# Attention with the scores two items ahead, the projections three, and the heads copied by VectorE

## The chip, the cores and the metric

One core of a Trainium2 chip runs the whole program. The metric is device time in microseconds (us) of one execution; lower is better. TensorE has two clock levels, 2.4 and 1.2 GHz; the profile gives the granted clock as a share of the higher.

## The reference

A model of four layers on 4096 rows of 128 values. Each layer normalises, runs an attention and a feed-forward on the result, and adds both to the residual. The layers differ; layer 3's attention, for instance, is

```python
Q, K, V = (proj(Wq, bq), proj(Wk, bk), proj(Wv, bv))        # 16 heads
scores = jnp.einsum('bhqd,bhkd->bhqk', Q, K) * scale
attn = jax.nn.softmax(scores, axis=-1)
out = jnp.einsum('bhqk,bhkd->bhqd', attn, V)
return out.transpose(0, 2, 1, 3).reshape(B, S, D) @ Wo + bo
```

Layers 0 and 1 have 16 heads of 64 (layer 1 is causal), layer 2 has one head of 128 (causal, with biases), layer 3 has 16 heads of 8 (with biases). All of it is float32.

## The kernel before

The program is a chain of stages, each ended by a barrier of all engines. The function `attention` is called for five of them: a0 (layer 0, 8 groups of 2 heads), a1 (layer 1, the same, causal), a2 (layer 2, one head) and layer 3 in two halves, a3 and c3, each with 2 groups of 4 heads that are spread to 32 columns apiece. No caller passes `rotary` or `window`; layer 2's inner network, which takes most of the time between a2 and a3, has a function of its own (`local_layers`) that the change doesn't touch.

A stage walks over items: one item is one group of heads for one batch entry of 256 tokens, so 128 items in a0 and in a1, 16 in a2, and 32 in a3 and in c3. The order of the work on each engine is written out by hand in `item`, once for each engine; engines meet through semaphores only. An item k goes through these steps:

- TensorE projects queries and keys (`project_qk`) and values (`project_v`) into PSUM, and ScalarE (a0, a1) or VectorE with a bias (a2, a3, c3) moves them to SBUF.
- For each head, TensorE makes the scores (`scores`, L486), VectorE the row maxima (`maxima`, L712; L709 where causal), ScalarE the exponentials and their sums (`exps`, L601), and VectorE divides (`normalise_probs`, L718 and L722).
- TensorE transposes the probabilities (`turn`, L494), ScalarE copies them to SBUF (`copy_probs`, L589), and TensorE weighs the values with them (`weigh`, L505 and L506).
- ScalarE copies the heads out of PSUM (`copy_heads`, L607), TensorE multiplies by the output weights (`output`, L514), VectorE adds to the residual (`add_output`, L729).

The steps of different items are interleaved: TensorE's `item` for k turns item k, makes the scores of k + 1, weighs k, projects k + 2, and gives the output of k. Heads go in passes of two. Two PSUM banks hold scores; head j uses bank j % 2, and a head's scores wait until the exponentials (the maxima, where causal) of the head two before it are done. The bank `out_p` holds the weighed heads in one half and the output in the other. In a3 and c3 the queries and keys of heads 0 and 1 lie in SBUF rows 0 to 63, those of heads 2 and 3 in rows 64 to 127 (`rows_of_head`).

Of the kernel before, what the change touches and what calls it, by code (L numbers as in the profile page):

```python
# [27 lines left out]
ALU = mybir.AluOpType  # L28
# [3 lines left out]
P = 128  # L32
# [254 lines left out]
def attention(core, name, w_dram, src_t, res, groups, heads, causal=False, window=False, scale=None,  # L287
              biased=False, rotary=None, layer=0, transfers=None):

    nc, hs, G, NB = core.nc, P // heads, groups, BATCH
    masked = causal or window
    keys = [(0, P), (P - WINDOW, 2 * P)] if window else [(0, P), (0, 2 * P)] if causal else [(0, 2 * P)] * 2
    blocks = [(0, 0), (0, 1), (1, 1)] if masked else [(0, 0), (0, 1), (1, 0), (1, 1)]
    late = P if masked else 0
    halves = min(G, 2)
    w_loads = (G // 2 + 1, max(G // 2, 1))
    ahead = 3 if rotary else 2


    shared = max(64 // hs, 1)
    product_rows = max(hs, 64)

# [8 lines left out]
    if rotary:  # L322
        projected, rows_ready, squares_ready, sums_ready, norms_ready, sin_done, summed, rotated, squares_summed = core.sems(
            name, "projected", "rows_ready", "squares_ready", "sums_ready", "norms_ready", "sin_done", "summed",
            "rotated", "squares_summed")

    with ExitStack() as ctx:
# [14 lines left out]
        if rotary:  # L342
            cos, sin = rotary
            squares, by_sin, rot = (sb(n, [P, 2, 2 * P]) for n in ("squares", "by_sin", "rot"))
            rows, by_cos = ([sb(f"{n}{i}", [P, 2, 2 * P]) for i in range(2)] for n in ("rows", "by_cos"))
            square_sums, norms = sb("square_sums", [P, 8]), sb("norms", [P, 8])
            rows_p = core.banks[2]
        qk_p, v_p = core.banks[0], core.banks[1]
        out_p = core.banks[3]
# [3 lines left out]

# [20 lines left out]
        def buffer(p, j):  # L374

            return (p * heads + j) % 2

        with nc.Block() as block:
# [19 lines left out]
            def _(pool):  # L398
# [5 lines left out]
                def norm_factors(a, p):  # L404
                    both = by_cos[p % 2]
                    pool.wait_ge(sums_ready, a + 1)
                    if began(a):
                        pool.wait_ge(rotated, a)
                    nc.gpsimd.tensor_tensor(norms[:], square_sums[:], core.minus_half[:, 0:8], ALU.pow)\
                        .then_inc(norms_ready, 1)  # L410
                    pool.wait_ge(sin_done, a + 1)
                    nc.gpsimd.tensor_tensor(both[:], both[:], by_sin[:], ALU.add).then_inc(summed, 1)
                    pool.wait_ge(norms_ready, a + 1)
                    pool.wait_ge(summed, a + 1)
                    pool.wait_ge(qk_projected, a)
                    nc.gpsimd.tensor_tensor(rot[:].rearrange("p t (h d) -> p (t h) d", d=hs),
                                            both[:].rearrange("p t (h d) -> p (t h) d", d=hs),
                                            along(norms[:], hs), ALU.mult).then_inc(rotated, 1)

                def start():  # L420
                    load_w(0, 0)
                    if transfers:
                        transfers[0](transferred)
                    if rotary:
                        for a in range(3):
                            norm_factors(a, a)
# [5 lines left out]
                def item(quad, p, buffers, b, gp):  # L432
                    if rotary:
                        norm_factors(quad * 4 + p + 3, p + 3)

                schedule(pool, start, item, group)
# [6 lines left out]
            def _(pe):  # L443
                def project_rows(a, quad, p, wb):
                    pe.wait_ge(x_loaded[p], (quad + 1) * DMA)
                    pe.wait_ge(rows_ready, a)
                    for t in range(2):
                        last = nc.tensor.matmul(rows_p[:, t * 2 * P:(t + 1) * 2 * P], x[p][:, tile_of(t)],
                                                w[wb][:, 0:2 * P], start=True, stop=True)
                    last.then_inc(projected, 1)  # L450

                def project_qk(a, quad, p, wb):
                    if rotary:
                        pe.wait_ge(rotated, a + 1)
                        pe.wait_ge(qk_ready, a)
                        for n in range(2):
                            for t in range(2):
                                last = nc.tensor.transpose(qk_p[:, (2 * n + t) * P:(2 * n + t + 1) * P],
                                                           rot[:, t, tile_of(n)], core.ident[:])
                        last.then_inc(qk_projected, 1)  # L460
                    else:
                        pe.wait_ge(x_loaded[p], (quad + 1) * DMA)
                        pe.wait_ge(qk_ready, a)
                        for n in range(2):
                            last = nc.tensor.matmul(qk_p[:, n * SEQ:(n + 1) * SEQ], w[wb][:, tile_of(n)], x[p][:],  # L465
                                                    start=True, stop=True)
                        last.then_inc(qk_projected, 1)
# [8 lines left out]
                def scores(item_b, p, j, first=False):  # L476
                    if j == 0:
                        pe.wait_ge(qk_ready, item_b + 1)
                    if not first and heads > 1:
                        pe.wait_ge(max_ready if masked else exp_done, item_b * heads + j - 1)  # L480
                    bank = scores_p[buffer(p, j)]
# [9 lines left out]
                def turn(item_b, p, j):  # L491
                    pe.wait_ge(probs_ready, item_b * heads + j + 1)
                    for n, (kt, qt) in enumerate(blocks):
                        last = nc.tensor.transpose(turned_p[buffer(p, j)][:, tile_of(n)], probs[p % 2][j][:, qt, tile_of(kt)],  # L494
                                                   core.ident[:])
                    last.then_inc(probs_turned, 1)

                def weigh(item_c, p, j):
                    if j == 0:
                        pe.wait_ge(v_ready, item_c + 1)  # L500
                        pe.wait_ge(added, item_c + 1)
                    pe.wait_ge(probs_t_ready, item_c * heads + j + 1)
                    of_head = slice(hs * j, hs * (j + 1))
                    pt = probs_t[buffer(p, j)]
                    nc.tensor.matmul(out_p[of_head, 0:SEQ], v[p % 2][:, 0, of_head], pt[:, 0:SEQ], start=True, stop=False)  # L505
                    last = nc.tensor.matmul(out_p[of_head, late:SEQ], v[p % 2][:, 1, of_head], pt[:, SEQ:], start=False,  # L506
                                            stop=True)
                    if j == heads - 1:
                        last.then_inc(heads_done, 1)

                def output(item_c, wb):
                    pe.wait_ge(heads_ready, item_c + 1)
                    for t in range(2):
                        last = nc.tensor.matmul(out_p[:, SEQ + t * P:SEQ + (t + 1) * P], heads_t[:, tile_of(t)],  # L514
                                                w[wb][:, 3 * P:4 * P], start=True, stop=True)
                    last.then_inc(out_ready, 1)

                def start():
                    pe.wait_ge(w_loaded[0], DMA)
                    if rotary:  # L520
                        project_rows(0, 0, 0, 0)
                        project_rows(1, 0, 1, 0)
# [3 lines left out]
                    if rotary:  # L526
                        project_rows(2, 0, 2, 0)
                    for j in range(heads):
                        scores(0, 0, j, first=j < 2)


                def item(quad, p, buffers, b, gp):
                    k, now = quad * 4 + p, buffers[0]
                    if now != buffers[ahead] and now == buffers[ahead - 1]:
                        loads = gp + 1 if buffers[ahead] else gp + 2
                        pe.wait_ge(w_loaded[buffers[ahead]], loads * DMA)
                    if rotary:
                        project_rows(k + 3, quad + (p + 3) // 4, (p + 3) % 4, buffers[3])
                    for pass_ in range(0, heads, 2):
                        pass_heads = range(pass_, min(pass_ + 2, heads))  # L540
                        for j in pass_heads:
                            turn(k, p, j)
                        for j in pass_heads:
                            scores(k + 1, p + 1, j)
                        for j in pass_heads:
                            weigh(k, p, j)
# [2044 lines left out]
```

## Time and profile before

| | |
|---|---|
| median of three runs | 6607.73 us (6604.6 to 6609.12) |
| span of the profiled execution | 6601.2 us |
| a0, first to last matmul | 74 to 810 us, 128 items |
| a1 | 1024 to 1686 us, 128 items |
| a2 | 2085 to 2161 us, 16 items |
| a3 and c3 | 5776 to 6106 us and 6246 to 6572 us, 32 items each |
| TensorE, VectorE, ScalarE, GpSimd busy | 90%, 73%, 62%, 43% of the span |

The profiled execution's time is known by its span, from the first to the last instruction; the runs' times hold some 6.5 us more that lie around it. PE is TensorE (PEld its weight loads), DVE VectorE, ACT ScalarE. In the rows, all names of a0 to a3 begin with `a_` and those of c3 with `c_`; `bank` is PSUM. The busy shares mix stages with different limits, so what the change is worth is read from the attention stages alone.

### The profile page before, as it was taken

To read this page: it belongs to the slowest core of one execution; us is meant where nothing else is said; L and a number is where in the kernel's file an instruction comes from. 1 tells how busy PE (TensorE), PEld (TensorE's weight loads), DVE (VectorE), ACT (ScalarE), POOL (GpSimd) and SP (SyncE) were. 2 spreads that over 40 slices of the span, in tenths; PEclk is the share of its full clock that TensorE was granted. 3 is DMA by queue.
4 is the path that set the end of the run, shared out by engine and by line. 5 is a ranking of instruction groups with operands and counts; after the bars stand their busy time and mean duration, and the time that the engine had idled before them with its cause. 6 is when DMAs were issued, how large, how long until landed. Compare 5 with 4: busy or idle time off the path is not lost. (4 is left out here: it accounts for less than half of the span.)

```text
span 6601.2 us, 218185 instructions
## 1 busy us (share of the span) xinstructions
PE 5949.6 (90%) x78558; PEld 4221.8 (64%) x78558; DVE 4789.0 (73%) x13795; ACT 4065.0 (62%) x10042; POOL 2856.5 (43%) x2915
## 2 busy tenths in 40 slices
PE   6999987888998899999999999999999999599898
PEld 4666665666665566666666666666666666477675
DVE  4555535555665788888888888888888888478287
ACT  4777645777323566666666666666666666366365
POOL 0000010000000577777777777777777777230120
PEclk9999988999999999999999999999999999699899
DMA  1000000000001343343334334333433433010310
GB/s 35 27 27 26 22 29 28 29 29 29 13 10 45 86 107 98 85 118 91 94 94 108 97 86 118 91 94 92 111 96 87 118 91 95 25 40 15 97 34 23
DMA packets 297443, 435.36 MB, mean 66 GB/s; under 512 B 56750, under 2 KB 139966, under 8 KB 296318
## 3 DMA queue, kind: packets, MB, share of 16 engines
q1 hardware_dynamic: 280958, 405.64, 23.3%
q0 software_dynamic: 7936, 24.28, 1.2%
q10 hardware_dynamic: 8448, 4.20, 0.2%
q8 instruction: 51, 0.84, 0.1%
q14 instruction: 50, 0.41, 0.0%
HBM read 256.81 MB, written 111.28 MB: 56 GB/s over the span
## 5 line engine op out<-in xcount | busy, mean ns | idle before, releaser
L1000 POOL TENSOR_TENSOR l_rot<-l_rot,l_by_sin 128x512 f32<-128x512 f32 x768 | 961.5, 1273 | 126.4 <-DVE l_by_sin L1406 126.4
L1007 POOL TENSOR_TENSOR l_rot<-l_rot,l_norms 128x512 f32<-128x512 f32 x768 | 786.3, 1055 | 454.9 <-DVE l_norms L1427 454.9
L1072 PE MATMUL bank<-w_w,l_x 128*128 (+1 forms) x1536 | 811.0, 637 | 86.7 <-issue 56.5
L1402 DVE TENSOR_TENSOR l_rot<-bank,l_cos 128x512 f32<-128x512 f32 x768 | 519.9, 677 | 350.3 <-ACT l_squares L1267 349.0
L402 POOL DMA_DIRECT2D a_w<-in_a x23 | 13.1, 568 | 1478.0 <-PE bank L514 1354.9
L1285 ACT ACTIVATE l_probs<-l_probs 128x512 f32<-128x512 f32 x384 | 241.1, 628 | 587.8 <-POOL l_probs L1014 587.8
L601 ACT ACTIVATE a_probs<-bank,a_neg_max 128x256 f32<-128x256 f32 x780 | 362.5, 475 | 270.8 <-DVE a_neg_max L712 270.8
L1267 ACT ACTIVATE l_squares<-bank 128x512 f32<-128x512 f32 x768 | 458.5, 597 | 108.1 <-PE bank L1072 97.9
L1406 DVE TENSOR_TENSOR l_by_sin<-bank,l_sin 128x512 f32<-128x512 f32 x768 | 522.8, 681 | 0.9 <-POOL l_rot L1000 0.9
L1087 PE MATMUL bank<-ident,l_rot 128*128 128x128 f32 x3072 | 467.7, 281 | 52.0 <-ACT l_probs_t L1290 24.1
L494 PE MATMUL bank<-ident,a_probs 128*128 128x128 f32 x2352 | 372.3, 281 | 148.9 <-DVE a_probs L722 148.9
L1279 ACT ACTIVATE l_qk<-bank 128x512 f32<-128x512 f32 x768 | 448.6, 597 | 91.5 <-PE bank L1087 89.5
L1020 POOL TENSOR_TENSOR l_probs<-l_probs,l_inverse 128x512 f32<-128x512 f32 x384 | 409.6, 1087 | 210.5 <-DVE l_inverse L1446 210.5
L1072 PEld LDWEIGHTS bank<-w_w,l_x 128*128 128x128 f32 x1536 | 248.8, 191 | 374.8 <-issue 369.6
L1411 DVE TENSOR_REDUCE l_square_sums<-l_squares 128x8 f32<-128x512 f32 x768 | 487.3, 676 | 0.0
L1087 PEld LDWEIGHTS bank<-ident,l_rot 128*128 128x128 f32 x3072 | 329.3, 140 | 190.8 <-ACT l_qk L1279 72.2
L712 DVE TENSOR_REDUCE a_neg_max<-bank 128x1 f32<-128x256 f32 x780 | 282.9, 418 | 224.0 <-PE bank L486 215.9
L589 ACT ACTIVATE a_probs_t<-bank 128x512 f32<-128x512 f32 (+1 forms) x656 | 362.6, 565 | 122.8 <-PE bank L494 122.8
L486 PE MATMUL bank<-a_qk 64*128 64x256 f32 (+2 forms) x2660 | 421.9, 382 | 4.2 <-DVE a_qk L664 3.5
L1014 POOL TENSOR_TENSOR l_probs<-l_probs,l_best 128x512 f32<-128x512 f32 x384 | 396.4, 1042 | 43.9 <-DVE l_best L1439 42.2
L465 PE MATMUL bank<-a_x,a_w 128*128 128x256 f32 x1248 | 358.3, 411 | 61.8 <-DMA a_w<-in_a 60.8
L1141 PEld LDWEIGHTS bank<-w_w,l_heads_t 128*128 128x128 f32 x3104 | 356.6, 193 | 84.8 <-issue 84.6
(267 smaller groups left out, 13957.0 us busy)
## 6 DMA issues: line engine op xcount, KB each, us to landing
l_v<-l_values SPq DMA_DIRECT2D x768, 256.0 KB, 4.8
l_values<-l_v_rows SPq DMA_DIRECT2D x192, 512.0 KB, 2.8
a_x<-normed_t SPq DMA_DIRECT2D x320, 128.0 KB, 2.0
l_stage_rows<-inner SPq DMA_DIRECT2D x98, 128.0 KB, 4.5
w_w<-in_w SPq DMA_DIRECT2D x6, 2048.0 KB, 10.3
l_shifted_half<-inner SPq DMA_DIRECT2D x98, 63.5 KB
f_w<-in_f SPq DMA_DIRECT2D x9, 514.5 KB, 3.3
a_w<-in_a POOLq DMA_DIRECT2D x18, 256.0 KB, 2.9
```

The lines of the kernel that those rows point to most:

```text
L486: last = nc.tensor.matmul(bank[:, t * SEQ + k0:t * SEQ + k1], queries, qk[p % 2][rows_of_head, keys_at + k0:keys_at + k1], start=True, sto ...
L1000: nc.gpsimd.tensor_tensor(rot[s][n][:], rot[s][n][:], by_sin[n % 2][:], ALU.add).then_inc(summed, 1)
L1007: nc.gpsimd.tensor_tensor(mine, mine, along(norms[s][:, 8 * n:8 * n + 8], HD), ALU.mult)\
L1014: nc.gpsimd.tensor_tensor(mine, mine, along(best[:, e, :], HD), ALU.subtract).then_inc(shifted, 1)
L1020: nc.gpsimd.tensor_tensor(mine, mine, along(inverse[:, e, :], HD), ALU.mult).then_inc(probs_ready, 1)
L1072: nc.tensor.matmul(rows_p[i][:], x[:, tile_of(i)], layer_w(layer, quad * QUAD, QUAD), start=True, stop=True).then_inc(rows_filled, 1)
L1087: last = nc.tensor.transpose(t_p[i][:, tile_of(n)], rot[s][2 * a + i][:, tile_of(n)], core.ident[:])
L1267: nc.scalar.activation(squares[i][:], rows_p[i][:], ACT.Square).then_inc(squared, 1)
L1279: nc.scalar.activation(qk[o][:, :, 2 * a:2 * a + 2, W + i * P:W + (i + 1) * P], t_p[i][:].rearrange("p (n h s) -> p n h s", n=2, h=2), ACT ...
L1402: nc.vector.tensor_tensor(rot[s][2 * a + i][:], rows_p[i][:], cos[:, i, :], ALU.mult)
L1406: nc.vector.tensor_tensor(dst, src[:, :, ::-1, :], table, ALU.mult).then_inc(sin_done, 1)
L1411: nc.vector.tensor_reduce(square_sums[:, 8 * n:8 * n + 8], squares[i][:].rearrange("p (h d) -> p h d", d=HD), AX, ALU.add)\
```

## The change

The parts for `rotary` and `window`, which no caller used, are deleted. In what is left:

- `scores` and the softmax steps run two items ahead of `turn` instead of one; the start of a stage makes the scores of two items.
- `project_qk` runs three items ahead instead of two; `project_v` stays at two.
- `output` writes to bank 2; the heads have bank 3 to themselves. The wait for the last `add_output` moves from `weigh` to `output`.
- `copy_heads` moves from ScalarE to VectorE, after the maxima of the last pass. In a2, a3 and c3 `biased_qk` follows it there, ahead of that pass's divisions.
- Heads go in the order n // 2 + n % 2 * (heads // 2): 0, 1 for two heads and 0, 2, 1, 3 for four.

```diff
+    order = [n // 2 + n % 2 * (heads // 2) for n in range(heads)]
+    passes = [list(enumerate(order))[n:n + 2] for n in range(0, heads, 2)]
...
-        qk_p, v_p = core.banks[0], core.banks[1]
-        out_p = core.banks[3]
+        qk_p, v_p, out_p, heads_p = core.banks[0], core.banks[1], core.banks[2], core.banks[3]
...
                 def output(item_c, wb):
                     pe.wait_ge(heads_ready, item_c + 1)
+                    pe.wait_ge(added, item_c + 1)
...
-                    for j in range(heads):
-                        scores(0, 0, j, first=j < 2)
-
+                    for n, j in enumerate(order):
+                        scores(0, 0, n, j, first=n < 2)
+                    project_qk(2, 0, 2, 0)
+                    for n, j in enumerate(order):
+                        scores(1, 1, n, j)
...
+                    for pass_heads in passes:
+                        for n, j in pass_heads:
+                            turn(k, p, n, j)
+                        for n, j in pass_heads:
+                            scores(k + 2, p + 2, n, j)
+                        for n, j in pass_heads:
+                            weigh(k, p, n, j)
+
+                    project_qk(k + 3, quad + (p + 3) // 4, (p + 3) % 4, buffers[3])
+                    project_v(k + 2, (p + 2) % 4, buffers[2])
                     output(k, now)
...
+                    for pass_heads in passes:
+                        for n, j in pass_heads:
+                            copy_probs(k, p, n)
+                        for n, j in pass_heads:
+                            exps(k + 2, p + 2, n, j)
                     if not biased:
-                        copy_qk(k + 2, p)
+                        copy_qk(k + 3, p + 3)
                         copy_v(k + 2, p, k + 1)
...
+                def copy_heads(item_c):
+                    dve.wait_ge(heads_done, item_c + 1)
+                    nc.vector.tensor_copy(heads_t[:], heads_p[:, 0:SEQ]).then_inc(heads_ready, 1)
...
+                    for a in range(2):
+                        for n, j in enumerate(order):
+                            maxima(a, a, n, j)
+                            normalise_probs(a, a, n, j)
+                        if biased and a == 0:
+                            biased_qk(2, 2, 0)
...
+                    for pass_heads in passes:
+                        for n, j in pass_heads:
+                            maxima(k + 2, p + 2, n, j)
+                        if pass_heads is passes[-1]:
+                            copy_heads(k)
+                            if biased:
+                                biased_qk(k + 3, p + 3, buffers[3])
+                        for n, j in pass_heads:
+                            normalise_probs(k + 2, p + 2, n, j)
                     if biased:
-                        if heads == 1:
-                            biased_qk(k + 2, p, buffers[2])
-                        dve.wait_ge(heads_done, k + 1)
                         biased_v(k + 2, p, buffers[2])
                     add_output(k, b)
```

On VectorE, one item of a stage with four heads (a3, c3) was written in this order: L712 are the maxima of a head, L718 and L722 its division, L662 and L664 `biased_qk`, L670 `biased_v`, L729 the addition.

```order
1523 L712 TENSOR_REDUCE a_neg_max<-bank 128x1 x2
1524 L700 REGISTER_ALU
1525 L712 TENSOR_REDUCE a_neg_max<-bank 128x1 x2
1526 L718 RECIPROCAL a_inverse<-a_sums 128x2
1527 L722 TENSOR_SCALAR a_probs_2<-a_probs_2,a_inverse 128x256 x2
1528 L659 REGISTER_ALU
1529 L662 TENSOR_SCALAR a_qk<-bank,a_w,scale_of_every_other 128x256 x2
1530 L664 TENSOR_SCALAR a_qk<-bank,a_w 128x256
1531 L718 RECIPROCAL a_inverse<-a_sums 128x2
1532 L722 TENSOR_SCALAR a_probs_3<-a_probs_3,a_inverse 128x256 x2
1533 L670 TENSOR_TENSOR a_v<-bank,a_w 128x256
```

The same second pass on VectorE in the changed kernel, where L571 are the maxima, L577 and L581 a division, L587 the new `copy_heads`, L548 and L550 `biased_qk`, and L556 `biased_v`:

```order
1618 L571 TENSOR_REDUCE a_neg_max<-bank 128x1 x2
1619 L560 REGISTER_ALU
1620 L571 TENSOR_REDUCE a_neg_max<-bank 128x1 x2
1621 L586 REGISTER_ALU
1622 L587 COPY a_heads_t<-bank 128x256
1623 L545 REGISTER_ALU
1624 L548 TENSOR_SCALAR a_qk<-bank,a_w,scale_of_every_other 128x256 x2
1625 L550 TENSOR_SCALAR a_qk<-bank,a_w 128x256
1626 L577 RECIPROCAL a_inverse<-a_sums 128x2
1627 L581 TENSOR_SCALAR a_probs_1<-a_probs_1,a_inverse 128x256 x2
1628 L577 RECIPROCAL a_inverse<-a_sums 128x2
1629 L581 TENSOR_SCALAR a_probs_3<-a_probs_3,a_inverse 128x256 x2
```

The copy has come in, and `biased_qk` stood between the two divisions of the pass and now stands ahead of both.

On TensorE, the end of one item of four heads and its last pass before: L494 is `turn`, L486 `scores` (those in one row follow each other without a wait), L505 and L506 `weigh`, L465 and L472 the projections, L514 `output`.

```order
1105 L494 MATMUL bank<-ident,a_probs_2 128x128 x4
1106 L492 REGISTER_ALU
1107 L494 MATMUL bank<-ident,a_probs_3 128x128 x4
1108 L480 REGISTER_ALU
1109 L486 MATMUL bank<-a_qk 128x256 x2
1110 L480 REGISTER_ALU
1111 L486 MATMUL bank<-a_qk 128x256 x2
1112 L505 MATMUL bank<-a_probs_t,a_v 32x256
...
1116 L462 ISA
1117 L465 MATMUL bank<-a_x,a_w 128x256 x2
1118 L472 MATMUL bank<-a_w,a_x 128x128 x2
1119 L514 MATMUL bank<-a_w,a_heads_t 128x128 x2
```

And the same place in the changed kernel (L431 `turn`, L423 `scores`, L441 `weigh`, L402 and L409 the projections, L451 `output`):

```order
1127 L431 MATMUL bank<-ident,a_probs_1 128x128 x4
1128 L429 REGISTER_ALU
1129 L431 MATMUL bank<-ident,a_probs_3 128x128 x4
1130 L417 REGISTER_ALU
1131 L423 MATMUL bank<-a_qk 128x256 x2
1132 L417 REGISTER_ALU
1133 L423 MATMUL bank<-a_qk 128x256 x2
1134 L441 MATMUL bank<-a_probs_t,a_v 32x256
...
1138 L399 ISA
1139 L402 MATMUL bank<-a_x,a_w 128x256 x2
1140 L409 MATMUL bank<-a_w,a_x 128x128 x2
1141 L451 MATMUL bank<-a_w,a_heads_t 128x128 x2
```

The kinds of row and their order are the same; what moved is which heads make a pass (1 and 3 instead of 2 and 3), and which items the rows belong to (scores of k + 2, queries and keys of k + 3).

## Rows read from the trace of the kernel before

**Rows 1.** Stretches inside a0, a1 and c3: engines' busy us, TensorE clock, DMA.

```profile
200.00:750.00 550.00, 500.17 (x3504) 365.31 (x3504) 322.23 (x1070) 400.09 (x1363) 3.28 (x6) 1.00 0.08 26
1100.00:1650.00 550.00, 487.63 (x3682) 363.93 (x3681) 320.73 (x1841) 412.32 (x1520) 3.75 (x7) 1.00 0.09 29
6273.00:6563.00 290.00, 290.00 (x1800) 211.23 (x1799) 243.41 (x750) 189.07 (x630) 36.12 (x39) 1.00 0.08 25
```

**Rows 2.** Waits, a0 from 200 to 750: total us, times, longest us.

```profile
PE bank L494 <- DVE a_probs L722: 49.8, 98, 0.5
```

**Rows 3.** Timeline of TensorE in a0: start us, us, operation, idle before.

```profile
92.92 1.04 PE L494 MATMUL bank<-ident,a_probs 128*128 128x128 f32 x8
93.89 1.14 PE L486 MATMUL bank<-a_qk 64*128 64x256 f32 x8
94.96 0.66 PE L505 MATMUL bank<-a_probs_t,a_v 128*64 128x256 f32 x4
...
97.39 0.61 PE L514 MATMUL bank<-a_w,a_heads_t 128*128 128x128 f32 x4
97.84 0.60 PE L494 MATMUL bank<-ident,a_probs 128*128 128x128 f32 x4
...
804.09 0.60 PE L494 MATMUL bank<-ident,a_probs 128*128 128x128 f32 x4
```

**Rows 4.** Timeline of TensorE at the start of a1.

```profile
1041.31 0.82 PE L494 MATMUL bank<-ident,a_probs 128*128 128x128 f32 x6
...
1045.59 0.49 PE L494 MATMUL bank<-ident,a_probs 128*128 128x128 f32 x3
...
1050.67 0.49 PE L494 MATMUL bank<-ident,a_probs 128*128 128x128 f32 x3
```

**Rows 5.** Timeline of TensorE in one item of c3.

```profile
6401.59 1.99 PE L486 MATMUL bank<-c_qk 64*128 64x256 f32 x8
6403.51 0.63 PE L505 MATMUL bank<-c_probs_t,c_v 128*32 128x256 f32 x4
...
6404.50 1.13 PE L465 MATMUL bank<-c_x,c_w 128*128 128x256 f32 x4
...
6407.33 1.99 PE L486 MATMUL bank<-c_qk 64*128 64x256 f32 x8
```

**Rows 6.** Timeline of VectorE and ScalarE in c3: item 1, one item, the last.

```profile
6273.00 0.76 DVE L712 TENSOR_REDUCE c_neg_max<-bank 128x1 f32<-128x256 f32 x2
...
6399.60 0.47 ACT L601 ACTIVATE c_probs<-bank,c_neg_max 128x256 f32<-128x256 f32 x1 [1.20 <-DVE c_neg_max L712]
6400.66 0.17 DVE L718 RECIPROCAL c_inverse<-c_sums 128x2 f32<-128x2 f32 x1 [0.22 <-ACT c_probs L601]
...
6401.57 0.17 DVE L718 RECIPROCAL c_inverse<-c_sums 128x2 f32<-128x2 f32 x1
...
6405.67 1.00 DVE L662 TENSOR_SCALAR c_qk<-bank,c_w,scale_of_every_other 128x256 f32<-128x256 f32 x2 [0.26 <-PE bank L465]
...
6406.97 0.16 DVE L718 RECIPROCAL c_inverse<-c_sums 128x2 f32<-128x2 f32 x1
...
6408.49 1.62 DVE L712 TENSOR_REDUCE c_neg_max<-bank 128x1 f32<-128x256 f32 x4
...
6409.28 0.47 ACT L601 ACTIVATE c_probs<-bank,c_neg_max 128x256 f32<-128x256 f32 x1 [1.20 <-DVE c_neg_max L712]
...
6563.34 1.62 DVE L712 TENSOR_REDUCE c_neg_max<-bank 128x1 f32<-128x256 f32 x4
```

**Rows 7.** Groups of VectorE, 30 to 70 us, with shapes: busy us, mean ns.

```profile
L2290 DVE COPY r_value<-bank 128x256 f32<-128x256 f32 x1 | 0.4, 425 | 16.4 <-PE bank L2217 16.4
```

**Rows 8.** Timeline of TensorE's weight loads in a2.

```profile
2123.16 0.52 PEld L486 LDWEIGHTS bank<-a_qk 128*128 128x128 f32 x4 [0.48 <-DVE a_qk L664]
...
2127.41 0.52 PEld L486 LDWEIGHTS bank<-a_qk 128*128 128x128 f32 x4 [0.47 <-DVE a_qk L664]
```

**Rows 9.** Timeline of VectorE at the start of c3.

```profile
6249.98 0.76 DVE L712 TENSOR_REDUCE c_neg_max<-bank 128x1 f32<-128x256 f32 x2 [0.70 <-PE bank L486]
...
6260.44 0.76 DVE L712 TENSOR_REDUCE c_neg_max<-bank 128x1 f32<-128x256 f32 x2
```

**Rows 10.** The page's DMA issues: count, KB each, us from issue to landing.

```profile
a_x<-normed_t SPq DMA_DIRECT2D x320, 128.0 KB, 2.0
```

More of the change, by code:

```diff
@@ L321, in attention @@
     (transferred,) = core.sems(name, "transferred")
[L322 to L325, printed above, removed]
     with ExitStack() as ctx:
@@ L430, in group @@
                     load_w(g + 1, 1 - half)
[L432 to L436, printed above, removed]
+                schedule(pool, start, lambda *a: None, group)
                 for buffer in range(2):
@@ L443, in _, with project_qk @@
             def _(pe):
-                def project_rows(a, quad, p, wb):
+                def project_qk(a, quad, p, wb):
                     pe.wait_ge(x_loaded[p], (quad + 1) * DMA)
[L446 to L467, printed above, removed]
+                    pe.wait_ge(qk_ready, a)
+                    for n in range(2):
+                        last = nc.tensor.matmul(qk_p[:, n * SEQ:(n + 1) * SEQ], w[wb][:, tile_of(n)], x[p][:],
+                                                start=True, stop=True)
+                    last.then_inc(qk_projected, 1)
                 def project_v(a, p, wb):
@@ L474, in project_v, with scores @@
                     last.then_inc(v_projected, 1)
-                def scores(item_b, p, j, first=False):
-                    if j == 0:
+                def scores(item_b, p, n, j, first=False):
+                    if n == 0:
                         pe.wait_ge(qk_ready, item_b + 1)
                     if not first and heads > 1:
-                        pe.wait_ge(max_ready if masked else exp_done, item_b * heads + j - 1)
-                    bank = scores_p[buffer(p, j)]
+                        pe.wait_ge(max_ready if causal else exp_done, item_b * heads + n - 1)
+                    bank = scores_p[buffer(p, n)]
                     rows_of_head = slice(product_rows * (j // shared), product_rows * (j // shared + 1))
@@ L525, in start @@
                         project_v(a, a, 0)
-                    if rotary:
-                        project_rows(2, 0, 2, 0)
-                    for j in range(heads):
-                        scores(0, 0, j, first=j < 2)
+                    for n, j in enumerate(order):
[3 more added lines that the diff above has]
+                        scores(1, 1, n, j)
                 def item(quad, p, buffers, b, gp):
                     k, now = quad * 4 + p, buffers[0]
[L534 to L546, printed above, removed]
-                    if rotary:
-                        project_v(k + 2, (p + 2) % 4, buffers[2])
-                    project_qk(k + 2, quad + (p + 2) // 4, (p + 2) % 4, buffers[2])
-                    if not rotary:
-                        project_v(k + 2, (p + 2) % 4, buffers[2])
+                    if now != buffers[3] and now == buffers[2]:
+                        loads = gp + 1 if buffers[3] else gp + 2
+                        pe.wait_ge(w_loaded[buffers[3]], loads * DMA)
+                    for pass_heads in passes:
[7 more added lines that the diff above has]
+                    project_v(k + 2, (p + 2) % 4, buffers[2])
                     output(k, now)
@@ L651, in _ @@
             def _(dve):
-                if window:
-                    for p in range(2):
-                        for j in range(heads):
-                            nc.vector.memset(probs[p % 2][j][:, 1, 0:P - WINDOW], 0.0)
                 def biased_qk(a, p, wb):
@@ L733, in start @@
                     dve.sem_inc(added, 1)
[L734 to L739 removed]
+                    if biased:
+                        for a in range(2):
                             biased_qk(a, a, 0)
                             biased_v(a, a, 0)
[L742 to L744 removed]
+                    for a in range(2):
+                        for n, j in enumerate(order):
+                            maxima(a, a, n, j)
+                            normalise_probs(a, a, n, j)
+                        if biased and a == 0:
+                            biased_qk(2, 2, 0)
```

209 lines of the change are left out of this document (46 added, 163 removed).

## The prediction

> **What bounds the kernel now.** I read the busy time by stretch first, to see which engine fills which stage, then the waits, then the timeline of single items. In c3 TensorE is busy for all of 290 us [rows 1]; from item to item the first maxima stand 9.678 us apart (6273.00 to 6563.34 in 30 items) [rows 6]. a3 runs the same lines at the same sizes. In a0 TensorE is busy for 500 of 550 us [rows 1], and once an item it waits, at the second `turn`, for a division: 49.8 us in 98 waits [rows 2]. From item 2 to item 127 an item takes (804.09 - 97.84) / 125 = 5.65 us [rows 3]. That is a chain and not a full engine: scores of k + 1, maxima, exponentials, division, and then the next item's `turn` needs the result.
>
> The start of a0 shows what an item costs without that wait. Item 1 found its probabilities ready: its transposes begin at 92.92, those of item 2 at 97.84, so 4.92 us [rows 3]. In a1 the same place gives 1045.59 - 1041.31 = 4.28 us, against 5.08 us for the next item [rows 4], in which the wait is back.
>
> **The change part by part.**
>
> *Scores two items ahead, a0 and a1.* The division of item k now ends about an item before its `turn`, so this wait goes, and TensorE's own 4.92 and 4.28 us remain. Nothing else in the loop reaches them: per item ScalarE is busy 400.09 / 550 x 5.65 = 4.11 us and VectorE 3.31 us in a0, and 3.81 and 2.96 us in a1 at 5.08 us an item [rows 1]; the copy of the heads leaves the first and comes to the second. I take the full difference for 127 intervals each: a0 127 x 0.73 = 92.7 us, a1 127 x 0.80 = 101.6 us. Bounds: no gain where another wait takes over, and these sums where none does.
>
> *The copy of the heads on VectorE.* No row shows a copy at this place; the nearest is a copy of 128x256 from PSUM by the same engine, 0.425 us [rows 7]. It stands behind four maxima. Maxima begin 1.16 us after the scores (6407.33 to 6408.49) and take 1.62 us at most [rows 5, 6], so the copy is through 1.16 + 1.62 + 0.43 = 3.2 us after the scores began; `output` is issued 97.39 - 93.89 = 3.50 us after them [rows 3]. It is hidden by `weigh` and the projections. If that cover were gone, each 0.1 us would cost 25 us over 255 items. Zero to 0.43 us an item is the bound; I take zero. In a1 both sides shrink. Queued behind it on VectorE are the divisions of k + 2, which are not needed for an item and a half.
>
> *The output's own bank.* `weigh` no longer waits for the last addition, `output` does, half an item later: nothing either way: an addition ends about half a microsecond ahead of the next maxima (6408.49) [rows 6], a whole item before either wait.
>
> *Queries and keys three items ahead.* x is loaded after the values of the item four before it are projected; the distance to its use shrinks from four items to three, still over 12 us against 2.0 us to land [rows 10]. Weights are fetched an item after a group begins and used a dozen later. SP's queue keeps its order. Cost zero.
>
> *Heads 0 and 2 in a pass, a3 and c3.* Before, both heads' scores in a pass read rows 0 to 63 (or both 64 to 127): 6401.59 to 6403.51, 1.92 us [rows 5]. In a0, where the two heads lie in different rows, as many matmuls of the same shape take 1.07 us [rows 3]. So a pass should save up to 0.85 us of TensorE, 1.70 us an item, and TensorE's own work would fall from 9.68 to 7.98 us. But then VectorE sets the pace, and I follow its new order from the first maxima (time 0):
>
> - the first exponentials start at 0.79 (6408.49 to 6409.28) and are done 1.06 later (6399.60 to 6400.66) [rows 6]: 1.85;
> - the second pass's scores wait for just those, since they use the same banks, and the second head's for the other exponentials 0.91 later, so the two no longer run side by side there: 1.92 us [rows 5]: 3.77;
> - `weigh` 0.99 us (6403.51 to 6404.50) [rows 5]: 4.76;
> - `project_qk`, and `biased_qk` starts 1.17 us after it (6404.50 to 6405.67) [rows 5, 6]: 5.93. VectorE finished the copy at about 5.4 and stands still;
> - behind it: from `biased_qk` to the next item's maxima it was 2.82 us with one division (6405.67 to 6408.49); now two follow, 0.91 more (6400.66 to 6401.57) [rows 6]: 9.66.
>
> So an item takes 9.66 us, as before 9.68: the TensorE time that the order saves turns into waits, because `biased_qk` now stands ahead of both divisions. I take 0 for 62 intervals. Bounds: VectorE's work, 243.41 / 290 x 9.678 = 8.12 us [rows 1], plus the copy, 8.55 us; and the chain with the copy inside it, 10.1 us.
>
> The Trainium skill's page "TensorE: Matmul & The Clock Gate" (Part 3: Packing small matmuls) states that matmuls in different row groups run concurrently. The trace agrees (1.07 against 1.92 us). By that rule alone a3 and c3 would gain 109 us and the kernel end near 6327 us; the chain gives none of it.
>
> *a2.* Its chain runs through `biased_qk`: 4.25 us an item, with 0.48 us of idle weight loading for it [rows 8]. With queries and keys an item further ahead this goes: 15 x 0.48 = 7 us, between 0 and twice that.
>
> *The longer start.* Two items' softmax now run head after head before the loop. In c3 four heads take 6260.44 - 6249.98 = 10.46 us, 2.6 us a head [rows 9]. In a3 and c3 VectorE is what the loop waits for, so the second item costs all of it, plus a `biased_qk` of 1.3 us (6405.67 to 6406.97) [rows 6]: 11.8 us each, 23.6. In a0 and a1 the two heads cost at most 5.2 us, and TensorE fills about half with the first item: 2.5 each, 1 in a2. Sum 29.6 us (bounds 24 to 36).
>
> **Sum.** - 92.7 - 101.6 - 7 + 0 + 29.6 = -171.7 us. The span of 6601.2 becomes 6429.5; the median of the runs lies 6.5 us above the span, so 6436 us.
>
> **The rivals.**
>
> *A: a0 and a1 find another wait.* The likeliest is the copy: 0.3 us of slack in a0 by my sum, and if `output` is late by 0.38 us half the gain is lost: 97 us, 6533 us. For it: on ScalarE the copy stood behind one head's exponentials, on VectorE it stands behind all four maxima of the pass. Against: `weigh` starts 1.07 us after the scores and takes about a microsecond [rows 3, 5], so the heads are there 0.7 us before the maxima end and nothing but the maxima holds the copy. 10%.
>
> *B: a3 and c3 gain.* If the stall ahead of `biased_qk` (0.5 us) vanishes, 64 x 0.55 = 35 us: 6401 us; at VectorE's floor of 8.55 us, 64 x 1.1 = 72 us: 6364 us. For it: the 1.07 us of a0's pairs. Against: the wait of the second pass for the exponentials. 9%. The whole saving of TensorE, 64 x 1.70 = 109 us, would come only if VectorE's 8.55 us were no floor: 6327 us, 1%. That case is the Trainium skill's rule of the page named above, with nothing else binding.
>
> *C: a3 and c3 lose.* If the copy waits for `weigh` and pushes `biased_qk`, 0.43 us an item, 28 us: 6464 us. 15%.
>
> *D: slower, by the clock.* In a3 and c3 TensorE now stands still for some 1.7 of 9.7 us, where it was never idle. If its granted clock falls to 1.2 GHz there, scores, `weigh` and projection in the chain above take 4 us more: 64 x 4 = 256 us, 6692 us. It decides from 172 / 64 = 2.7 us an item on. Against: in a0 it stands still half a microsecond in each 5.65 us and the clock is granted at 1.00 [rows 1]. 3%.
>
> *E: the change doesn't take the wait away,* and only the start is paid: 6637 us. 2%.
>
> **How the numbers follow.** The forecast has 60%, with a range of its own from 6415 to 6460 (the start's bounds, 0.2 us an item in a3 and c3, 0.05 in a0 and a1). With C and the near end of B, 6395 to 6490 holds 8 in 10. Faster than before by over 0.2% (13 us, about what a measurement here can tell from no change): the forecast, A, B and C, 0.94 after a little for the unforeseen; slower, D and E, 0.04; between, 0.02.
>
> **What would show it.** Right: in a0 and a1 TensorE busy throughout, items at 4.92 and 4.28 us, no wait of `turn` for a division; in c3 first-pass scores at 1.07 us, second-pass ones near 1.9 us waiting for exponentials, VectorE waiting for the projection ahead of `biased_qk`, items near 9.7 us; 22 us from the first maxima of c3 to the loop. Wrong: `output` waiting for the copy, a c3 item under 9.3 or over 10 us, or a clock under 1.00 there.

## The result, and the profile after

| | median of the runs | lowest to highest | runs |
|---|---|---|---|
| before | 6607.04 us | 6604.60 to 6609.12 | 4 |
| after | 6416.67 us | 6410.55 to 6422.43 | 4 |

The ratio is 0.9717, with a 95% interval from 0.9706 to 0.9729. The forecast was 6436 us, 19 us too high; its range, 6415 to 6460, held the time by 1.7 us. The profiled execution of after took 6410.55 us, with a span of 6408.9: some 1.7 us, and not 6.5, lie around a span, here and in the runs below. So before's profiled execution was some 5 us faster than the median of its runs, and after's was 6.1 us faster; the forecast's step of 6.5 us from span to median came out near only because both were.

This table sets the two traces side by side. A stage reaches from the first start to the last end of its own lines on TensorE, VectorE and ScalarE; an item is the median distance of `output`'s matmuls. (Before's c3 has its first matmul at 6242 us, not at 6246.)

| stage | before, us | after, us | difference | forecast | item before, after |
|---|---|---|---|---|---|
| a0 | 736.99 | 648.42 | -88.6 | -90.2 | 5.649, 4.917 |
| a1 | 663.31 | 571.98 | -91.3 | -99.1 | 5.080, 4.277 |
| a2 | 81.11 | 74.12 | -7.0 | -6 | 4.250, 3.647 |
| a3 | 330.58 | 333.73 | +3.2 | +11.8 | 9.678, 9.400 |
| c3 | 335.49 | 338.38 | +2.9 | +11.8 | 9.678, 9.400 |
| all else | 4453.7 | 4442.3 | -11.4 | 0 | |
| span | 6601.2 | 6408.9 | -192.3 | -171.7 | |

"All else" runs the same code in both. It took 4442.3 to 4448.9 us in the eleven traces that hold the changed attention (after and ten of the runs below), and 4452.7 and 4453.7 us in the two that don't (before and before_copy_vector). So part of the 11.4 us is spread from trace to trace; whether the change has a hand in the rest is not shown.

Stretches inside a0, a1 and c3 of after, with the columns of [rows 1]:

```profile
200.00:650.00 450.00, 450.00 (x3298) 344.33 (x3296) 333.07 (x1098) 340.26 (x1187) 3.28 (x6) 1.00 0.09 30
1100.00:1220.00 120.00, 120.00 (x955) 94.58 (x954) 92.62 (x505) 96.06 (x367) 0.54 (x1) 1.00 0.10 33
6085.00:6375.00 290.00, 275.56 (x1852) 192.72 (x1852) 249.21 (x804) 182.55 (x617) 30.55 (x33) 1.00 0.08 24
```

TensorE now has no idle time in a0 and a1; in c3, where it had none before, it has 14 us. One item of a0 on TensorE:

```profile
238.39 0.61 PE L451 MATMUL bank<-a_w,a_heads_t 128*128 128x128 f32 x4
238.84 1.04 PE L431 MATMUL bank<-ident,a_probs 128*128 128x128 f32 x8
239.80 1.14 PE L423 MATMUL bank<-a_qk 64*128 64x256 f32 x8
...
243.75 1.04 PE L431 MATMUL bank<-ident,a_probs 128*128 128x128 f32 x8
```

From `turn` to `turn` it is 4.91 us, all eight transposes stand in one row, and the wait of [rows 2] is gone. One item of c3, TensorE and then VectorE:

```profile
6200.13 1.14 PE L423 MATMUL bank<-c_qk 64*128 64x256 f32 x8
6201.20 0.63 PE L441 MATMUL bank<-c_probs_t,c_v 128*32 128x256 f32 x4
...
6203.75 2.04 PE L423 MATMUL bank<-c_qk 64*128 64x256 f32 x8 [0.46 <-ACT c_probs L513]
6205.71 0.63 PE L441 MATMUL bank<-c_probs_t,c_v 128*32 128x256 f32 x4
...
6206.71 1.13 PE L402 MATMUL bank<-c_x,c_w 128*128 128x256 f32 x4
```

```profile
6201.89 1.41 DVE L571 TENSOR_REDUCE c_neg_max<-bank 128x1 f32<-128x256 f32 x4
...
6206.83 0.42 DVE L587 COPY c_heads_t<-bank 128x256 f32<-128x256 f32 x1
6207.88 0.99 DVE L548 TENSOR_SCALAR c_qk<-bank,c_w,scale_of_every_other 128x256 f32<-128x256 f32 x2 [0.62 <-PE bank L402]
...
6209.18 0.15 DVE L577 RECIPROCAL c_inverse<-c_sums 128x2 f32<-128x2 f32 x1
...
6209.90 0.16 DVE L577 RECIPROCAL c_inverse<-c_sums 128x2 f32<-128x2 f32 x1
...
6210.63 0.42 DVE L556 TENSOR_TENSOR c_v<-bank,c_w 128x256 f32<-128x256 f32 x1
...
6211.29 1.08 DVE L571 TENSOR_REDUCE c_neg_max<-bank 128x1 f32<-128x256 f32 x3
```

The first pass's scores take 1.07 us (6200.13 to `weigh` at 6201.20), the second's 1.96 us behind a wait for exponentials, and VectorE stands still for 0.62 us ahead of `biased_qk`, with both divisions behind it: the places that the forecast named. Only the end of the chain is shorter.

In a1 items take 4.277 us, but at three places, 32 items apart, two items take 10.6 to 12.1 us together in place of 8.55, 7.6 us in all. The waits of VectorE in a1, from 955 to 1500 (total us, times, longest us):

```profile
DVE a_waited L563 <- issue: 7.9, 3, 2.7
```

The timeline of VectorE and TensorE at the first of them:

```profile
1088.61 0.06 DVE L563 MEMSET a_waited<- 128x1 f32 x1 [2.67 <-issue]
...
1090.25 0.71 PE L451 MATMUL bank<-a_w,a_heads_t 128*128 128x128 f32 x4 [1.39 <-DVE a_heads_t L587]
```

And the queue that carries instructions, 955 to 1500 (packets, MB, share of the DMA engines), and then within this one stop, 1085.95 to 1088.61:

```profile
q14 instruction: 20, 0.16, 0.1%
```

```profile
q14 instruction: 1, 0.01, 0.8%
```

VectorE stops for 2.67 us though the scores it needs are there (TensorE made them at 1085.62 to 1086.48), so the copy and `output` are late. Every 32 items the outermost loop jumps back to its start, just ahead of each stop, and one packet of this queue starts within each.

### The profile page after: what moved, and what is told of

Read it like the earlier page. It is cut to its first block and busy times, and to the rows that moved or that the text cites. A ratio compares the mean times of both kernels' runs of the same rounds, so it can differ in the third digit from the quotient of the medians.

```text
span 6408.9 us, 219169 instructions
## 1 busy us (share of the span) xinstructions
PE 5863.1 (91%) x78630; PEld 4183.0 (65%) x78630; DVE 4898.2 (76%) x14213; ACT 3958.4 (62%) x9762; POOL 2856.7 (45%) x2915
## 5 line engine op out<-in xcount | busy, mean ns | idle before, releaser
L423 PE MATMUL bank<-a_qk 64*128 64x256 f32 (+2 forms) x2696 | 408.1, 385 | 25.5 <-ACT a_probs L513 22.6
L402 PE MATMUL bank<-a_x,a_w 128*128 128x256 f32 x1264 | 364.4, 412 | 61.6 <-DMA a_w<-in_a 60.7
L581 DVE TENSOR_SCALAR a_probs<-a_probs,a_inverse 128x256 f32<-128x256 f32 (+1 forms) x1348 | 397.9, 338 | 23.7
L978 PE MATMUL bank<-l_probs_t,l_v 64*64 64x32 f32 x24576 | 399.0, 220 | 0.4 <-issue 0.4
L978 PEld LDWEIGHTS bank<-l_probs_t,l_v 64*64 64x64 f32 x24576 | 377.6, 135 | 33.3 <-issue 33.3
## 6 DMA issues: line engine op xcount, KB each, us to landing
w_w<-in_w SPq DMA_DIRECT2D x6, 2048.0 KB, 10.5
```

Source lines behind the costliest of these rows:

```text
L423: last = nc.tensor.matmul(bank[:, t * SEQ + k0:t * SEQ + k1], queries, qk[p % 2][rows_of_head, keys_at + k0:keys_at + k1], start=True, sto ...
L978: ins = nc.tensor.matmul(s_p[i][HD * e:HD * (e + 1), at:at + W], v[keys, j, head * HD:(head + 1) * HD], probs_t[e][keys, at:at + W], start ...
```

## The experiments

All ratios are to the kernel before, timed beside each (its medians there were 6600.9 to 6603.2 us). Differences of a few us between runs are read from the lengths of the stages in the traces.

**heads_in_order**: the pairs undone.

```
-    order = [n // 2 + n % 2 * (heads // 2) for n in range(heads)]
+    order = list(range(heads))
```

> The changed kernel with its heads in the order 0, 1, 2, 3; a3 and c3 alone are touched. My theory (the chain through VectorE and the exponentials sets an item of a3 and c3 at 9.40 us): the scores of the first pass take 1.92 us in place of 1.07, but they end 0.7 us before VectorE comes to them (6201.20 to 6201.89), so the first maxima hardly move; what stands behind them on TensorE moves by 0.85 us, of which 0.51 us is a wait for the exponentials ahead of the second pass's scores. The rest, some 0.35 us, reaches the chain: 62 x 0.35 = 22 us, about 6439 us, item 9.75 us. Rival (the pairs are worth their whole TensorE time): 0.85 us an item, 53 us, about 6470 us. Rival (the pairs are worth nothing): 6417 us.

6436.73 us, ratio 0.9746 [0.9732, 0.9759]; an item of a3 and c3 takes 9.678 us. The windows of c3:

```profile
6120.00:6390.00 270.00, 270.00 (x1674) 196.09 (x1673) 227.58 (x727) 165.60 (x559) 14.84 (x17) 1.00 0.07 20
```

TensorE is full again, as in [rows 1], so the pairs are worth 9.678 - 9.400 = 0.278 us an item here, 17 us, of the 0.85 that they free: VectorE's chain keeps the rest. My size was near, for a slightly wrong reason: TensorE's fullness and no later chain sets 9.678.

**bias_between**: `biased_qk` between the last two divisions.

```
-                            if biased:
+                            if biased and heads == 1:
                                 biased_qk(k + 3, p + 3, buffers[3])
                         for n, j in pass_heads:
+                            if biased and heads > 1 and n == heads - 1:
+                                biased_qk(k + 3, p + 3, buffers[3])
                             normalise_probs(k + 2, p + 2, n, j)
```

> The changed kernel with the biased queries and keys of a3 and c3 between the two divisions of the last pass, where they stood before the change, in place of ahead of both. My theory (the chain of an item is maxima, exponentials, second scores, weighing, projection, biased queries and keys, and behind them everything that VectorE still has to do): one division, 0.72 us, moves from behind the biased queries and keys into the 0.62 us in which VectorE waits for the projection. An item falls from 9.40 to about 8.8 us, 62 x 0.6 = 37 us, about 6380 us; TensorE's work of 9.68 less 0.85, 8.83 us, is the floor. Rival (the division has to wait for the exponentials of the second pass and pushes the biased queries and keys): nothing gained, 6417 us or up to 20 us more.

6381.20 us, 0.9663 [0.9649, 0.9676]; items of 8.815 us. The windows of c3, and VectorE there:

```profile
6100.00:6350.00 250.00, 250.00 (x1702) 177.22 (x1700) 229.92 (x738) 167.81 (x569) 12.30 (x14) 1.00 0.07 21
```

```profile
6207.67 0.17 DVE L577 RECIPROCAL c_inverse<-c_sums 128x2 f32<-128x2 f32 x1
6207.87 0.61 DVE L581 TENSOR_SCALAR c_probs<-c_probs,c_inverse 128x256 f32<-128x256 f32 x2
6208.40 0.99 DVE L548 TENSOR_SCALAR c_qk<-bank,c_w,scale_of_every_other 128x256 f32<-128x256 f32 x2
```

A division fills the stall, no wait is left ahead of `biased_qk`, and TensorE is full at 8.82 us. So the chain had been the bound, and this wait was the part of it that could be filled.

**old_for_four_heads**: a3 and c3 with the attention of before.

```
-            attention(core, "a3", t["a3"], xn_t, res, ...
+            attention_before(core, "a3", t["a3"], xn_t, res, ...
```

> The changed kernel for a0, a1 and a2, and the kernel before's attention for a3 and c3. My theory (a3 and c3 gain 62 x 0.28 = 17 us in the loop and lose 24 us in the longer start): the two stages get shorter by about 6 us together, so about 6411 us, and all of the change's gain is a0's, a1's and a2's. Rival (the look ahead and the pairs pay in a3 and c3 too): 6434 us or more.

6412.09 us, 0.9712 [0.9699, 0.9725]; a3 and c3 take 331.25 and 336.11 us, 4.8 us less than in after. All of the change's gain is that of a0, a1 and a2.

**old_with_pairs**: the same, with the pairs alone.

```
+                    h = order[j]
-                    rows_of_head = slice(product_rows * (j // shared), product_rows * (j // shared + 1))
+                    rows_of_head = slice(product_rows * (h // shared), product_rows * (h // shared + 1))
...
-                    of_head = slice(hs * j, hs * (j + 1))
+                    of_head = slice(hs * order[j], hs * (order[j] + 1))
```

> As old_for_four_heads (the attention of before in a3 and c3, of the changed kernel elsewhere), with the heads of a3 and c3 in the order 0, 2, 1, 3 as the one addition: scores one item ahead, biased queries and keys between the divisions, the copy on ScalarE. My theory (before, TensorE's 9.68 us were the bound and the softmax chain had room; the pairs take 0.85 us of it where two heads' scores really run side by side, and the item ahead is not needed): item 8.83 us if one pass pairs, 62 x 0.85 = 53 us under 6412: about 6360 us; 8.0 to 8.5 us and down to 6340 if both passes pair, VectorE's own 8.12 us being the floor. Rival (the pairs pay only with scores two items ahead, because the division then is in the way): item 9.4 to 9.68 us, 6395 to 6412 us.

6355.98 us, 0.9625 [0.9612, 0.9639]; items of 8.818 us. The pairs alone bring 56 us, and looking further ahead adds nothing to the item. My theory of one bound, a full TensorE, is not shown, though: from 6060 to 6310 TensorE is busy for 245.45 of 250 us here, and for all of 250 in bias_between. The items are equally long, but here the softmax on VectorE and ScalarE may set them; no run tells these apart. The second item's softmax at the start costs a3 316.41 - 304.11 = 12.3 us and c3 319.80 - 308.22 = 11.6 us (bias_between less this kernel, whose items are alike).

**copy_on_scalar**: the heads' copy back on ScalarE, ahead of the last exponentials.

```
-                            copy_heads(k)
...
+                            if heads > 1 and n == heads - 1:
+                                copy_heads(k)
                             exps(k + 2, p + 2, n, j)
```

> The changed kernel with the copy of the heads back on ScalarE, ahead of the exponentials of the last head of a pass; the rest is as changed. My theory (the copy is hidden on either engine, and TensorE alone paces a0 and a1): items of a0 at 4.92 us, of a1 at 4.28 us, of a3 and c3 at 9.40 us; the only thing that can go is the 2.67 us in which VectorE stands still at three places of a1, each 32 items apart, if these belong to the length of VectorE's code in the loop: 7.6 us less, about 6409 us; without that, 6417 us. Rival (the copy on VectorE is part of the gain): a0 and a1 lose up to 0.36 us an item, 255 x 0.36 = 92 us, about 6509 us.

6438.35 us, 0.9752 [0.9738, 0.9765]: a miss. a0 keeps 4.919 us, but an item of a1 takes 4.426 us. TensorE and ScalarE there:

```profile
1184.80 0.93 PE L423 MATMUL bank<-a_qk 64*128 64x128 f32 x8
...
1189.23 0.39 PE L423 MATMUL bank<-a_qk 64*128 64x128 f32 x2
```

```profile
1186.44 0.40 ACT L517 ACTIVATE a_probs<-a_probs,a_neg_max 128x128 f32<-128x128 f32 x1 [0.74 <-DVE a_neg_max L576]
...
1187.33 0.36 ACT L506 ACTIVATE a_heads_t<-bank 128x256 f32<-128x256 f32 x1
...
1188.73 0.37 ACT L490 ACTIVATE a_qk<-bank 128x256 f32<-128x256 f32 x1
```

I read a ring here, a chain that ends where the next item's begins: scores at 1184.80, exponentials from 1186.44, copy, queries and keys ready at 1189.10, the next scores at 1189.23: 4.43 us. Without the copy's 0.26 us it would be 4.17, under TensorE's 4.28. After bears this out: scores at 1187.52, queries and keys ready at 1191.55, and the next scores only 0.25 us later, at 1191.80, in place of 0.13 us. The ring is read from starts alone, since the profile counts TensorE as busy here for 129.73 of 130 us (1100 to 1230). The copy's move is worth 18 us in a1 (590.1 against 572.0 us). The stop at the loop's end is now ScalarE's, 1.60 us.

**before_copy_vector**: before, with this copy on VectorE as the one change.

```
-                            if heads > 1 and j == heads - 1:
-                                copy_heads(k)
                             exps(k + 1, p + 1, j)
...
+                        if pass_heads[-1] == heads - 1:
+                            copy_heads(k)
```

> The kernel before with the copy of the heads on VectorE, behind the maxima of the last pass and ahead of the divisions, as its only change; scores stay one item ahead. In a0 and a1 of before ScalarE makes this copy between the exponentials of the two heads (0.36 us, 0.26 from start to start). My theory (the wait of TensorE for the division is a chain in which those exponentials stand): a0 and a1 get shorter by 0.26 us an item, 254 x 0.26 = 66 us: about 6540 us, items of a0 at 5.39 and of a1 at 4.82 us; a3 and c3 unchanged, since TensorE is their bound. Rival (only looking further ahead shortens a0 and a1): 6607 us. Rival (the copy on VectorE pushes the division by as much as ScalarE gains): 6600 us.

6539.62 us, 0.9907 [0.9891, 0.9922]; items of 5.378 and 4.815 us. TensorE's wait of [rows 2], in the same stretch of a0:

```profile
PE bank L494 <- DVE a_probs L714: 25.0, 103, 0.2
```

It halves, from 0.5 to 0.24 us an item. The exponentials stand in the chain that TensorE waited for, and over a third of the gain in a0 and a1 (67.5 of 185.9 us) can be had without looking further ahead.

**two_more_copies**: how far the copy is from the path.

```
+                    for i in range(2):
+                        nc.vector.tensor_copy(spare[i][:], heads_p[:, 0:SEQ])
                     nc.vector.tensor_copy(heads_t[:], heads_p[:, 0:SEQ]).then_inc(heads_ready, 1)
```

> The changed kernel with two more copies of the heads ahead of the one that counts, written to tiles that nothing reads: it measures how far the copy is from the path. In the changed kernel's a0 the copy ends at 237.79 and the output's matmuls start at 238.39, 0.60 us later; in a1 1083.84 and 1084.42. Two more copies take about 0.7 us, VectorE's pitch for such operations being 0.33 to 0.36 us. My theory (0.5 us of slack, then every item late by what is over): about 0.2 us x 255 = 50 us in a0 and a1, some 6 us in a3 and c3, where VectorE stands still for 0.62 us an item behind the copy: about 6470 us, items of a0 near 5.1. Rival (0.3 us of slack, as the prediction's sum has it): 0.4 us x 255 = 102 us and more, about 6520 us. Rival (an output that is late for some tenths costs nothing, since the chain has an item of slack): a0 and a1 unchanged, 6417 to 6425 us.

6478.32 us, 0.9812 [0.9796, 0.9827]; items of 5.145 and 4.518 us, 0.23 and 0.24 more; a3 and c3 unchanged. The two copies add 0.67 us (the third begins at 302.74, the first at 302.07), so the slack is some 0.44 us. The 6 us that I had expected in a3 and c3 did not come.

**pairs_and_start**: old_with_pairs, starts two heads at a time (the attention of before likewise).

```
-                        for n, j in enumerate(order):
-                            maxima(a, a, n, j)
-                            normalise_probs(a, a, n, j)
+                        for pass_heads in passes:
+                            for n, j in pass_heads:
+                                maxima(a, a, n, j)
+                            for n, j in pass_heads:
+                                normalise_probs(a, a, n, j)
```

> As old_with_pairs, and in the starts of all five stages the maxima of the two heads of a pass go ahead of their two divisions, in place of maxima and division head after head. My theory (a head costs 2.57 us at the start because VectorE waits 1.09 us for the exponentials each time; two heads at a time cover each other): about 1.2 us less for each pass of a3 and c3, 4 passes, 5 us; up to 2 us in a0 and a1, where TensorE fills the start: 5 to 7 us under old_with_pairs. Rival (the exponentials on ScalarE set the start): no difference.

6333.10 us, 0.9595 [0.9581, 0.9608]: 23 us, four times what I expected; a0, a1, a3 and c3 give 5.6 to 6.9 each. The first block is the start of a0 in old_with_pairs, the second in this kernel:

```profile
85.00:90.00 5.00, 4.35 (x16) 3.25 (x16) 2.89 (x10) 2.45 (x11) 0.00 (x0) 0.69 0.00 0
90.00:95.00 5.00, 4.74 (x15) 2.25 (x14) 2.37 (x8) 3.75 (x14) 0.00 (x0) 0.50 0.00 0
```

```profile
85.00:90.00 5.00, 4.58 (x27) 3.12 (x26) 4.28 (x16) 4.34 (x17) 0.00 (x0) 1.00 0.00 0
90.00:95.00 5.00, 5.00 (x38) 3.85 (x37) 3.40 (x12) 3.48 (x13) 0.56 (x1) 1.00 0.29 82
```

The column behind POOL is TensorE's granted clock. Head after head, TensorE waits 0.92 and 1.38 us for exponentials, and the clock falls to 0.50 (1.2 GHz), which draws out all that follows; in pairs of heads, with waits of 0.92 and 0.41 us, it is 1.00 here. In a3 it is 0.50 for the first 20 us in old_with_pairs (5583 to 5603), and here 0.62, 1.00, 0.66 and 1.00 in four stretches of 5 us (5571 to 5591). I had counted only VectorE's waits.

**ahead_bias_start**: after with both edits, bias_between and the new starts.

> The changed kernel in all five stages (scores two items ahead in a3 and c3 too), with the biased queries and keys between the divisions, as in bias_between, and the starts two heads at a time, as in pairs_and_start. My theory (an item of a3 and c3 takes 8.82 us either way, the item further ahead buys nothing there and costs a second item's softmax at the start): items at 8.82 us; a0 and a1 start 12 us sooner than in bias_between, a3 and c3 save the 6.5 us that pairs_and_start showed for one item twice: 6381 - 12 - 26 = about 6343 us, 10 us over pairs_and_start. Rival (with the shorter start the item further ahead pays in a3 and c3): 6333 us or less.

6351.46 us, 0.9621 [0.9608, 0.9634]; items of 8.815 us, and 18 us over pairs_and_start: a3 and c3 take 10.8 and 10.1 us more. A second item at the start costs about that in both forms of start. It is 8 us more than I expected: the new starts took 8.4 and 7.8 us off a3 and c3, where I had counted 13 each.

**code_shift_40** and **code_shift_80**: pairs_and_start with 40 and 80 memsets ahead of VectorE's work in a1.

```
+                    if causal and heads > 1:
+                        for i in range(40):
+                            nc.vector.memset(unread[:, i:i + 1], 0.0)
```

> As pairs_and_start, with 40 memsets of single columns, which nothing reads, ahead of VectorE's work in a1, where it waits some 10 us for the first projection anyway: they only shift the place of the loop's code. At three places of a1, 32 items apart, VectorE stands still for 2.7 us (8.1 us in all), and the queue that carries instructions shows 20 packets in this stage (0.16 MB) against 4 in the kernel before. Theory 1 (the loop's code lies badly against what is kept at hand, and the place decides): another length of what stands ahead changes the stops; all of them gone would be 5 to 8 us, about 6326 us. Theory 2 (the length of the loop's own code decides): three stops of 2.7 us as before, 6333 us.

> As code_shift_40, with 80 memsets. Theory 1 (the place of the loop's code decides): stops of another length than with none or with 40, or none, 6326 to 6333 us. Theory 2 (its length decides): three stops of 2.7 us, 6333 us.

With 40: 6338.52 us, 0.9603 [0.9588, 0.9618], three stops of 2.7 us and three more of up to 0.9. With 80: 6329.18 us, 0.9581 [0.9566, 0.9596], no stop, and the 127 items of a1 take 543.1 us (549.4 in pairs_and_start). The instruction queue in a1 (955 to 1485) with 80:

```profile
q14 instruction: 3, 0.02, 0.0%
```

Theory 1: the loop's code is as long as before and the stops are gone, so its place decides. code_shift_80 has the lowest median here, but its interval overlaps that of pairs_and_start, and a3 and c3, which the edit leaves alone, took 3.0 and 2.2 us more in it; the effect is shown by a1's items, not by the median.

## Why the prediction came out as it did

- **The wait in a0 and a1**: right. The 127 intervals shrank by 716.82 - 624.42 = 92.4 us in a0 (forecast 92.7). In a1 it was 93.5 for 101.6; without the stops it would be 644.49 - 543.13 = 101.4.
- **"Nothing else in the loop reaches them"**: right for after, but on too weak a ground, busy time. a1's ring through ScalarE would reach it with the copy where it was (copy_on_scalar).
- **The copy hidden**: right; rivals A and E fell. The slack was 0.44 us, the sum had 0.3. Its move is also a gain, which the forecast left to the look ahead.
- **The pairs give nothing in a3 and c3**: the mechanism was right, the term mis-sized by 16.5 us. The term was taken as 0, and the items came to 291.8 and 291.7 us for 300.0 in each stage. The chain up to `biased_qk` came to 5.99 us (forecast 5.93); from there to the next maxima it was 3.41 us for 3.73: this tail is the step that failed. The second division cost 0.72 us (6209.18 to 6209.90), not 0.91: in [rows 6] 0.91 was the distance at which exponentials arrive, and behind `biased_qk` they are long done. The rest of the tail was 0.13 us shorter than in [rows 6]. Rival B's wait is the one that bias_between removed; rivals C and D did not come, the clock in c3 being 1.00. D took TensorE to stand still for 1.7 of 9.7 us, as if both passes paired; by the chain's own unpaired second pass it is 0.83, and it measured 0.47 an item (14.4 of 290 us).
- **The skill's rule**: the Trainium skill's page "TensorE: Matmul & The Clock Gate" (Part 3: Packing small matmuls) states that matmuls in different row groups run concurrently. The trace agrees for scores that are issued together (1.07 us, against 1.96 where the second head's are held back). Of the 109 us that the prediction worked out from it, an estimate, 17 came with the chain and 56 without it.
- **The longer start**: right in sum. From a stage's first instruction to its first `output` a3 and c3 got 10.6 and 10.5 us longer (forecast 11.8 each), a0 4.1 and a1 2.4 (2.5 each), a2 2.0 (1): 29.6 us, as forecast. That the sum is exact is luck: its misses cancel, and a0's start alone varies by 2.0 us between traces of the same code. From the first maxima of c3 to the loop it was 22.04 us (6054.94 to 6076.98), for the 22 forecast. What the forecast left out is TensorE's clock: in a0 from 85 to 90 and from 90 to 95 us it was granted at 0.50 and 0.83 before, and at 0.52 and 0.50 after. old_with_pairs shows the second item's price by itself.
- **a2**: 9.0 us in its 15 intervals for 7, 0.60 an item. No run undoes the third item of projections or the output's own bank alone, so what each of them is worth is not shown. (An addition ends 0.05 us ahead of the next maxima in before's c3, at 6408.44, not half a microsecond; nothing hangs on it.)
- **The sum**: the spans differ by 20.6 us more than forecast. 16.5 are the items of a3 and c3, 11.4 code that is the same in both, 2.0 a2; a1 takes back 8.1 and small terms 1.2. So the time lies just inside the range, and more than half of its distance from the forecast is in code that the change leaves alone.

Left open is why before's loop in a1 did not stop; the instruction queue shows 4 packets there (1040 to 1680), about as few as in code_shift_80.

## What to carry to other kernels

When an engine is relieved, follow the next chain by the pitch of each operation where it will stand, not by a pitch that some other engine set. A look ahead pays where a chain, and not a full engine, sets the pace; where an engine is full or nearly so, it only lengthens the start, as in a3 and c3. Put work that is ready into the stall ahead of an operation that waits.

## What the runs showed of the hardware

VectorE's loop in a1 stopped 2.7 us at each jump of its outermost loop, with 20 instruction packets in the stage; 40 more instructions ahead of it added three stops of up to 0.9 us, 80 made all of them vanish, with 3 packets. The Trainium skill's page "Runtime: NRT & Kernel Launch" (Instruction fetch mechanics) states that a taken branch to code outside what the engine holds makes it wait for a fetch. The trace agrees: each jump is followed by a stop of 2.6 to 2.7 us, and one packet of the instruction queue starts within it; that the packet ends the stop is inferred.

A softmax of one head at a time let TensorE's clock fall to 0.50 at a0's start; two at a time kept it at 1.00 (85 to 95 us), and a0 was 6.6 us shorter.
